# A tuned convolution block: first halves of all clips ahead of the second halves

### What is the reference?

```python
# x: (32, 128, 14, 14) f32, four clips of 8 frames
def _gn(v, G=32, eps=1e-05): ...    # (v - mean) / sqrt(var + eps) over 4 channels x 14 x 14

def _L0_conv_ref(x, W_weight):      # 5 taps over time, PAD_L = 4, 4 heads of 32 channels
    w_logits = einsum('tbc,oc->tbo', xt, W_weight).reshape(T, B, H, K)
    weights = softmax(w_logits, axis=-1)
    windows = stack([xpad[k:k + T] for k in range(K)], axis=-1)   # frames t-4 .. t
    return einsum('tbhrk,tbhk->tbhr', windows, weights)

def _L1_conv_ref(x, weight, bias, delta, coded):
    x_q = clip(round(x / 2**delta), -n, n - 1) * 2**delta         # per group of 16 channels
    return conv2d(x_q, weight, 3x3, padding 1) + bias

x = x + _L0_conv_ref(_gn(x), L0_conv_W_weight)
x = x + _L1_conv_ref(_gn(x), L1_conv_weight, L1_conv_bias, L1_conv_delta, L1_conv_coded)
```

### Which lines change?

The eight chunks are worked in the order 0, 2, 4, 6, 1, 3, 5, 7: the first halves of the four clips, then the four second halves. Loads, tap lists, counts of the semaphores and the stores follow that order, and the lists of steps of all engines are newly interleaved. The matrix that spreads the probabilities (`sel`) is widened by GpSimd and no longer by VectorE. VectorE takes the first statistics ahead of the tap weights. The store of the last pair is split: its first frame goes out from the queue of SyncE after its own addition, the second from ScalarE's. The diff, cut:

```diff
+ORDER = [0, 2, 4, 6, 1, 3, 5, 7]
...
-ROWS_BEFORE_MOMENTS = [[0, 0, 0, 1, 2], [2, 4, 4, 6, 6, 8, 8, 8]]
+ROWS_BEFORE_MOMENTS = [[0, 0, 0, 1, 2], [2, 4, 5, 5, 6, 7, 8, 8]]
 MOMENTS_BEFORE_MOMENTS = [[(0, 0), (1, 0), (2, 0), (3, 0), (4, 0)], [(5, 0), (5, 1), (5, 2), (5, 3), (5, 4), (5, 5), (5, 6), (5, 7)]]
 
-MOMENTS_BEFORE_TURN = [(3, 0), (4, 0), (5, 1), (5, 1), (5, 3), (5, 3), (5, 5), (5, 5)]
+MOMENTS_BEFORE_TURN = [(3, 0), (4, 0), (5, 1), (5, 1), (5, 2), (5, 4), (5, 5), (5, 6)]
...
+        def half(c):
+            return ORDER[c] % 2
+
+        def taps(c):
+            return len(TAP_ORDER[half(c)])
+
         def tap_count(c, j):
 
-            return (c // 2) * sum(NTAP) + (c % 2) * NTAP[0] + j + 1
+            return sum(taps(d) for d in range(c)) + j + 1
 
         def tap_buffer(c, j):
             return tap_ps[tap_count(c, j) % 2]
 
         def add_count(c, j):
 
-            return (c // 2) * (sum(NTAP) - 2) + (c % 2) * (NTAP[0] - 1) + ADDED[c % 2].index(j) + 1
-
-        def pool_adds(c):
-
-            return ADDED[c % 2][:-2] if c == CH - 1 else ADDED[c % 2]
+            return sum(taps(d) - 1 for d in range(c)) + ADDED[half(c)].index(j) + 1
+
+        def all_added(c):
+            return add_count(c, taps(c) - 1)
+
+        def product_buffer(c, j):
+            return prod[c % 2][ADDED[half(c)].index(j)]
 
         def first_frame(c, j):
 
-            return max(0, PAD_L - TAP_ORDER[c % 2][j] - HB * (c % 2))
+            return max(0, PAD_L - TAP_ORDER[half(c)][j] - HB * half(c))
 
         def cols(t, c, i=0, w=CW):
-            return t[:, c * CW + i * PX:c * CW + i * PX + w]
+            o = ORDER[c] * CW + i * PX
+            return t[:, o:o + w]
...
             for c in range(CH):
-                sp.dma_start(images(cols(x_sb, c)), x_d[:, c * HB:(c + 1) * HB, :]).then_inc(x_in[c], 16)
+                sp.dma_start(images(cols(x_sb, c)), x_d[:, ORDER[c] * HB:(ORDER[c] + 1) * HB, :]).then_inc(x_in[c], 16)
                 if c == 3:
                     sp.dma_start(wc_raw[:], w_conv.rearrange("o i h w -> o (i h w)")).then_inc(wc_in, 16)
             for c in range(CH):
                 for pair in range(2):
                     sp.wait_ge(finished, 2 * c + pair + 1)
-                    i = c * HB + 2 * pair
-                    sp.dma_start(out_d[:, i:i + 2, :], images(cols(x1_sb, c, 2 * pair, PAIR))).then_inc(stored, 16)
-            sp.wait_ge(stored, 2 * 16 * CH)
+                    i = ORDER[c] * HB + 2 * pair
+                    n = 1 if (c, pair) == (CH - 1, 1) else 2
+                    sp.dma_start(out_d[:, i:i + n, :], images(cols(x1_sb, c, 2 * pair, n * PX))).then_inc(stored, 16)
+            sp.wait_ge(stored, 16 * (2 * CH + 1))
...
             pe.wait_ge(warm_ready, 1)
+            keep_warm(8, first_bank)
+            tap_weight_transpose()
+            keep_warm(1, first_bank)
+            moments(0, 0)
             keep_warm(3, first_bank)
-            tap_weight_transpose()
-            keep_warm(6, first_bank)
-            moments(0, 0)
             small_transposes()
             keep_warm(2, first_bank)
             moments(0, 1)
-            keep_warm(5, first_bank)
-            token_logits(0, 0, 4)
+            keep_warm(3, first_bank)
+            token_logits(0, 0, 2)
+            keep_warm(1, first_bank)
+            token_logits(0, 2, 4)
+            keep_warm(4, first_bank)
+            moments(0, 2)
+            weight_transposes(0)
+            keep_warm(3, first_bank)
+            weight_transposes(1)
             keep_warm(2, first_bank)
-            weight_transposes(0)
-            moments(0, 2)
-            weight_transposes(1)
-            keep_warm(7, first_bank)
             token_logits(1, 0, 1)
-            weight_transposes(2)
+            keep_warm(1, first_bank)
             token_logits(1, 1, 2)
             turn_probabilities(0)
             token_logits(1, 2, 4)
+            keep_warm(2, first_bank)
+            weight_transposes(2)
             keep_warm(2, first_bank)
             moments(0, 3)
             keep_warm(1, first_bank)
             spread_tap(0, 0)
             spread_tap(0, 1)
-            keep_warm(6, conv_ps[1][:])
+            keep_warm(3, conv_ps[1][:])
             spread_tap(0, 2)
             count_fitting()
             keep_warm(2, conv_ps[1][:])
+            token_logits(2, 0, 1)
             turn_probabilities(1)
+            token_logits(2, 1, 2)
             spread_tap(0, 3)
-            token_logits(2, 0, 2)
             keep_warm(1, conv_ps[1][:])
+            token_logits(2, 2, 3)
+            keep_warm(1, conv_ps[1][:])
+            token_logits(2, 3, 4)
+            keep_warm(2, conv_ps[1][:])
             spread_tap(1, 0)
+            moments(0, 4)
+            keep_warm(1, conv_ps[1][:])
             spread_tap(1, 1)
-            keep_warm(2, conv_ps[1][:])
-            moments(0, 4)
-            token_logits(2, 2, 3)
-            spread_tap(1, 2)
-            token_logits(2, 3, 4)
-            keep_warm(3, conv_ps[1][:])
             pe.wait_ge(general_ready, 1)
             is_general = pe.value_load(general[:], min_val=0, max_val=1)
+            keep_warm(1, conv_ps[1][:])
+            moments(1, 0)
+            keep_warm(4, conv_ps[1][:])
+            spread_tap(1, 2)
+            token_logits(3, 0, 1)
+            turn_probabilities(2)
+            token_logits(3, 1, 2)
             spread_tap(1, 3)
-            keep_warm(3, conv_ps[1][:])
-            moments(1, 0)
+            token_logits(3, 2, 4)
             keep_warm(1, conv_ps[1][:])
-            spread_tap(1, 4)
-            keep_warm(2, conv_ps[1][:])
-            turn_probabilities(2)
-            token_logits(3, 0, 4)
             spread_tap(2, 0)
-            keep_warm(3, conv_ps[1][:])
             spread_tap(2, 1)
-            convolve(10)
+            keep_warm(1, conv_ps[1][:])
+            convolve(8)
             spread_tap(2, 2)
-            convolve(3)
-            token_logits(4, 0, 1)
+            convolve(4)
+            token_logits(4, 0, 2)
...
-            moments(1, 6)
-            convolve(45)
+            convolve(40)
             moments(1, 7)
-            convolve(65)
+            convolve(66)
...
+            def store_last():
+
+                act.wait_ge(finished, 2 * CH + 1)
+                i = (ORDER[CH - 1] + 1) * HB - 1
+                act.dma_start(out_d[:, i:i + 1, :], images(cols(x1_sb, CH - 1, HB - 1, PX))).then_inc(stored, 16)
 
...
+            def selection():
+
+                pool.wait_ge(sel_s_ready, 2)
+                pool.tensor_copy(sel[:].rearrange("p i k (h c) -> p (i k h) c", h=HEADS),
+                                 sel_s[:].rearrange("p i k h -> p (i k h)").unsqueeze(2).to_broadcast(
+                                     [P, 2 * NL, P // HEADS])).then_inc(sel_ready, 1)
...
             inverse_deviation(0, 0)
             shift(0, 0)
+            fixed_zeros()
             step_power()
+            limit_power()
             inverse_deviation(0, 1)
             shift(0, 1)
-            fixed_zeros()
-            limit_power()
+            selection()
             inverse_deviation(0, 2)
             shift(0, 2)
             inverse_deviation(0, 3)
             add_tap(0, 0)
+            add_tap(0, 2)
+            add_tap(0, 3)
+            shift(0, 3)
             pool.wait_ge(general_ready, 1)
             is_general = pool.value_load(general[:], min_val=0, max_val=1)
-            add_tap(0, 2)
-            shift(0, 3)
-            add_tap(0, 3)
-            add_tap(1, 1)
-            add_tap(1, 2)
             inverse_deviation(1, 0)
             scale(0)
             shift(1, 0)
+            add_tap(1, 0)
+            add_tap(1, 2)
+            quantise_general(0, 0)
             add_tap(1, 3)
-            quantise_general(0, 0)
-            add_tap(1, 4)
             inverse_deviation(0, 4)
-            shift(0, 4)
             add_tap(2, 0)
...
-            def selection():
-
-                dve.wait_ge(sel_s_ready, 2)
-                dve.tensor_copy(sel[:].rearrange("p i k (h c) -> p (i k h) c", h=HEADS),
-                                sel_s[:].rearrange("p i k h -> p (i k h)").unsqueeze(2).to_broadcast(
-                                    [P, 2 * NL, P // HEADS])).then_inc(sel_ready, 1)
...
-                a = c % 2
                 if j == 0 and c >= 2:
-                    dve.wait_ge(added, add_count(c - 2, NTAP[a] - 1))
-                k, f = TAP_ORDER[a][j], first_frame(c, j)
-                dst = images(cols(x1_sb, c) if j == FIRST[a] else prod[a][j][:])
-                frames = images(g_sb[:])[:, HB * c - PAD_L + k + f:HB * c - PAD_L + k + HB, :]
+                    dve.wait_ge(added, all_added(c - 2))
+                k, f = TAP_ORDER[half(c)][j], first_frame(c, j)
+                dst = images(cols(x1_sb, c) if j == FIRST[half(c)] else product_buffer(c, j)[:])
+                i = HB * ORDER[c] - PAD_L + k
+                frames = images(g_sb[:])[:, i + f:i + HB, :]
```

(260 more changed lines are left out.)

217 lines of the change are left out of this document (84 added, 133 removed).

### What does the profiler show before the change?

How to read it: one execution, slowest core, us unless ns; L and a number is a source line. 1 busy time by engine, 2 the same in 40 slices (tenths; PEclk the granted TensorE clock), 3 DMA queues, 4 the chain that set the end, 5 groups by cost and what they waited for, 6 DMA issues and landing times.

```text
span 102.3 us, 1933 instructions
## 1 busy us (share of the span) xinstructions
PE 93.7 (92%) x604; PEld 82.8 (81%) x604; DVE 79.7 (78%) x229; ACT 59.6 (58%) x153; POOL 61.5 (60%) x80
## 2 busy tenths in 40 slices
PE   0998999969779999999999999999999999999970
PEld 0253957447348999999999999999999999999950
DVE  1399999999999799998899995699588698422220
ACT  0400199988359987898695958496307909247000
POOL 6204485197889998998878999925649670040000
PEclk9999999999999999999999999999999999999999
DMA  1999920000000000020202022020400222040222
GB/s 35 314 354 371 334 83 3 0 6 0 0 0 0 6 6 0 0 79 0 85 0 78 17 71 76 0 82 0 158 6 0 88 79 79 3 153 13 76 79 79
DMA packets 8769, 7.19 MB, mean 70 GB/s; under 512 B 415, under 2 KB 8628, under 8 KB 8756
## 3 DMA queue, kind: packets, MB, share of 16 engines
q1 hardware_dynamic: 8720, 7.01, 21.5%
q10 hardware_dynamic: 36, 0.01, 0.1%
HBM read 3.81 MB, written 3.21 MB: 69 GB/s over the span
## 4 chain that ended last, share of the span: by engine, by line
PE 70%; DVE 24%; POOL 1%; issue 1%; DVEq 0%; POOLq 0%
PE conv_ps L345 49%; PE tap_ps L335 8%; DVE st L964 8%; PE front_ps L304 8%; DVE prod L1062 3%; PE turn_ps L317 2%; DVE x_sb L1062 2%; DVE w_lo L1110 2%; PE tap_ps L351 1%; PE turn_ps L286 1%; DVE rc L1034 1%; DVE front_ps L1039 1%; DVE mx L1018 1%; DVE dif L1023 1%; DVE sel L929 1%
## 5 line engine op out<-in xcount | busy, mean ns | idle before, releaser
L345 PE MATMUL conv_ps<-q,w_hi 128*128 128x364 f32 (+1 forms) x144 | 48.6, 337 | 0.0
L345 PE MATMUL conv_ps<-q,w_lo 128*128 128x364 f32 (+1 forms) x144 | 48.1, 334 | 0.0
L828 POOL TENSOR_TENSOR x_sb<-x_sb,prod 128x784 f32<-128x784 f32 (+3 forms) x26 | 38.6, 1485 | 7.1 <-DVE x_sb L1062 3.7
L345 PEld LDWEIGHTS conv_ps<-q,w_hi 128*128 128x128 f32 x144 | 27.2, 189 | 0.1
L345 PEld LDWEIGHTS conv_ps<-q,w_lo 128*128 128x128 f32 x144 | 27.3, 189 | 0.0
L780 POOL TENSOR_TENSOR rstd<-ve,neg_half 128x4 f32<-128x4 f32 (+1 forms) x13 | 15.1, 1160 | 18.1 <-DVE ve L1000 18.1
L1062 DVE TENSOR_TENSOR prod<-g_sb,tap_ps 128x784 f32<-128x784 f32 (+3 forms) x28 | 21.8, 784 | 1.9 <-ACT tap_ps L612 1.1
L593 ACT ACTIVATE u_int<-x_sb,sh,scl 128x196 int32<-128x196 f32 x32 | 16.6, 558 | 6.5 <-POOL sh L797 6.3
L335 PE MATMUL tap_ps<-rows,sel 128*128 128x392 f32 (+1 forms) x64 | 18.0, 357 | 0.0
L1082 DVE SCALAR_TENSOR_TENSOR x_sb<-conv_ps,bias_mean,x_sb 128x196 f32<-128x196 f32 x32 | 11.9, 413 | 7.6 <-PE conv_ps L345 7.6
L964 DVE BATCH_NORM_STATS2 st<-x_sb 128x6 f32<-128x392 f32 x32 | 17.1, 564 | 0.2
(11 more groups left out here) (72 smaller groups left out, 80.1 us busy)
## 6 DMA issues: line engine op xcount, KB each, us to landing
x_sb<-in_x_dram SPq DMA_DIRECT2D x8, 392.0 KB, 6.4
out_dram<-x_sb SPq DMA_DIRECT2D x16, 196.0 KB, 2.4
wc_raw<-in_L_conv_weight_dram SPq DMA_DIRECT2D x1, 576.0 KB, 6.5
wd_raw<-in_L_conv_W_weight_dram ACTq DMA_DIRECT2D x1, 10.0 KB
delta_row<-in_L_conv_delta_dram ACTq DMA_DIRECT2D x1, 0.0 KB
coded_row<-in_L_conv_coded_dram ACTq DMA_DIRECT2D x1, 0.0 KB
small_rows<-in_L_conv_bias_dram ACTq DMA_DIRECT2D x1, 0.5 KB
```

Source lines behind the costliest of these rows:

```text
L345: return pe.matmul(o, weights[:, dy * KS + dx, :], q[:, pair, r0 + dy - 1:r1 + dy - 1, c0 + 2 * (dx - 1):c1 + 2 * (dx - 1)], **flags)
L828: pool.tensor_tensor(xs, xs, prod[c % 2][j][:, f * PX:CW], ALU.add).then_inc(added, 1)
```

### How fast was the old version?

| What | Value |
|---|---|
| Median of three runs | 104.11 us (103.97 to 104.32) |
| Profiled execution | 103.98 us, of which the span of the profile is 102.3 us |
| TensorE matmuls (PE) | 93.7 us busy, 92% of the span |
| VectorE (DVE) | 79.7 us, 78% |
| ScalarE (ACT) | 59.6 us, 58% |
| GpSimd (POOL) | 61.5 us, 60% |
| Chain that ended last | PE 70%, DVE 24% |
| Granted TensorE clock | full in all slices |
| Additions on GpSimd | 26, 38.6 us |

### What was expected?

VectorE was taken to bound the start, TensorE the rest until the tail. Start gain 2.8, less 0.9 taps and 0.1 stalls, plus 0.1 store, made 1.9 us less: 102.2 us, range 100.9 to 104.0 us.

### Faster or slower?

Run time went down by 1.6%.

The changed kernel took 102.69 us (median of 102.24, 102.44, 102.94 and 106.07 us) against 104.18 us before: a ratio of 0.984, 95% interval 0.982 to 0.987, that is 1.6 us less.

A forecast was written before the change was run, and what follows sets the result against it.

The forecast's parts named there:

- The kernel is a start bounded by VectorE, then a stretch bounded by TensorE, then a tail: Whole kernel: VectorE chain to 33.46 us, TensorE alone to 98.95 us, then the last addition and store.
- The start gets 2.8 us shorter: Before the first convolution matmul: about 3.5 us off VectorE, taken as 2.8 us because some turns into waits.
- the fewer columns of the second chunk's products: VectorE before the convolution: four products over 1,960 columns replace five over 3,920, 2.3 us less.
- The selection matrix leaves VectorE, 0.73 us, and 0.5 us of idle time go: VectorE's start: matrix widening gone, 0.73 us; 0.5 us counted of 1.77 us idle for tap weights before first statistics.
- TensorE gets 0.9 us of tap matmuls back: TensorE's stretch: half the second chunk's taps come later, five full taps at 0.36 us against half that, costing 0.9 us.
- Four full chunks in a row fit beside TensorE: Second part: VectorE about 9.1 and GpSimd about 9.2 of 10 us busy, fitting barely.
- The 0.1 us of stalls: Second part: allowance of 0.1 us for TensorE waiting while four full chunks follow one another.
- the strongest rival: Second halves overload VectorE and GpSimd; TensorE waits about 1 us for each of three chunks, 105.1 us; slower overall 0.11.
- The split store is worth 0.1 us: Tail: last store waits for one frame and carries half the bytes, about 0.1 us off 3.3 us.

### Why was the prediction right, and where its terms were off?

The main cause, outright: the first convolution matmul starts 2.68 us earlier (30.78 against 33.46 us), because VectorE, the engine that bounds the time until then, reaches the second variance of the first chunk, and the probabilities of the third right behind it, 2.42 us earlier (27.31 against 29.73 us). About 0.67 us of that come from the start, 1.75 us from two products of the second chunk that were moved behind the variance. The last 0.26 us lie behind the variance, where TensorE's own list with its filler matmuls ended last in the kernel before and quantisation does now. The move pays only together with the new order. With the order kept and the two products put back, the kernel took 104.6 us, as long as the kernel before (104.2 us). With the natural order kept and the two products moved, it took 108.2 us: four full products with a scaling by ScalarE in between then stand between the variance and the convolution. TensorE, full from the start of the convolution on, then gave back 1.06 us, and 1.6 us remained (ratio 0.984; 102.69 us in the median).

Point by point:

- **The kernel is a start bounded by VectorE, then a stretch bounded by TensorE, then a tail.** Right. The changed kernel divides the same way: 30.78, 66.55 and 3.37 us, with no wait of TensorE in the second part.
- **The start gets 2.8 us shorter (out of about 3.5 us counted).** Measured 2.68 us. The forecast took 2.3 us of these 3.5 from the fewer columns of the second chunk's products. As product time that was nearly right: in the kernel before the five products took 4.8 us (0.94, 1.83 and 2.06 us), in the changed one the four take 2.7 us (0.76, 0.96 and 1.02 us). The reason given was incomplete: fewer columns ahead of the convolution shorten the start only as far as they leave the stretch ahead of the second variance, since quantisation, which ends 3.4 us after the variance's start, is what the first convolution matmul then waits for. The prediction did not ask where in the list the products stand. The kernel with the short products put back ahead of the variance shows the price. In two runs in which x came equally late (VectorE waited for it up to 8.29 and 8.34 us) it was 1.7 us: 104.86 us with the products ahead of the variance, 103.12 us with them behind it; the products themselves are 1.44 us of that. So the closeness of 2.8 and 2.68 us is in part luck. With the short products ahead of the variance the convolution started 0.26 us earlier than in the kernel before, and about 1.0 us earlier by an estimate that takes out the 0.76 us by which that run was late before these products; 0.67 us of this is the start, so the fewer columns by themselves were worth about 0.35 us and not 2.3.
- **The selection matrix leaves VectorE, 0.73 us, and 0.5 us of idle time go.** Amount too large, attribution wrong. The kernel before with only the first statistics ahead of the tap weights and the matrix on GpSimd took 103.4 us, 0.75 us less (ratio 0.993). With the matrix on VectorE again, but ahead of the first statistics, the changed kernel took 102.5 us (102.37 to 103.12): the statistics then start at 4.14 us, against 3.99 us in the changed kernel and 5.31 us before. The early place of the statistics brings the gain, not GpSimd's help; and the statistics can't start before x arrives, at 3.99 to 4.30 us in four of the traces.
- **TensorE gets 0.9 us of tap matmuls back.** Right: along the chain the tap matmuls take 8.81 us from the convolution's start on, against 7.90 before, 0.91 us more. The whole stretch is 1.06 us longer. The convolution's 288 matmuls take 50.50 against 49.85 us, 0.65 us more, and the small matmuls of logits, probabilities and statistics 7.24 against 7.74 us, 0.50 us less. The forecast had neither, and why a convolution matmul takes 2 ns more is not settled.
- **Four full chunks in a row fit beside TensorE, VectorE at about 9.1 and GpSimd at about 9.2 of 10.** They fit, with more room than that: 8.7 and 8.3 us of 10 between 60 and 70 us, and from 60 to 90 us 24.3 and 20.2 of 30. The 0.1 us of stalls did not come. So the strongest rival, waits of 1 us for each of the last three quantised chunks and 105.1 us, did not happen.
- **The split store is worth 0.1 us.** It is worth nothing that shows. From the last matmul to the end of the span it is 3.37 us with the split store, 3.37 us with one store, and 3.35 us before. The second frame's store can be issued only after the second addition, at 98.14 us, and the undivided one waits for that same addition; so only the smaller size could help. It did not: the last store of 98 KB took 2.1 us from issue to landing, and the undivided one of 196 KB, in the kernel with one store, about 2.2 us (0.37 us of issue and 1.8 us of waiting). The Trainium skill, "DMA: Bandwidth & Descriptors", section "Anatomy of one DMA — SWDGE (gpsimd) path", gives a fixed part of about 2.0 us that does not scale with the size, for transfers issued by GpSimd. The stores here are issued by other engines, and 2.1 and 2.2 us for one and two frames agree with such a fixed part.

The sum of the prediction, 2.8 - 0.9 - 0.1 + 0.1 = 1.9 us, stands against 2.68 - 1.06 - 0.02 = 1.60 us in the span of the profiled runs and 1.62 us between the means that the ratio compares (102.54 against 104.16 us). The start is 0.12 us less than forecast and TensorE's stretch 0.06 us longer than taps and stalls together; the 0.1 us of the store were not there.

### What carries over to other kernels?

- In a statically ordered pipeline, ask of each saved operation whether it stood ahead of the one result that the next engine waits for. Here the same short products cost 1.7 us of kernel time when they stood ahead of the variance.
- An order of work and the lists made for it are one change. Here the order with the old lists took 116 to 118 us, the new lists in the old order 117 us, and the two moved products in the old order 108 us, against 104 us before and 102.7 us for order and lists together. So a half that loses does not condemn the pair.
- Before an operation is handed to another engine, look for a wait on its own engine: the matrix fitted into 1.57 us of waiting for x.

### What did the runs show of the hardware?

- **A few waits of TensorE cost more than themselves.** In the kernel with the two products moved in natural order TensorE waited 0.8 and 0.45 us around 28 us, then 1.9 us at 32 us, and from 33 to 39 us its granted clock was 0.50, that is 1.2 GHz of 2.4: a matmul of 364 columns took 0.50 us in place of 0.34. In the changed kernel with natural order TensorE waited 2.0 us up to 33.3 us, 2.0 us up to 49.0 us and 4.5 us up to 58.4 us, and the clock behind and between these waits was lower (PE, PEld, DVE, ACT, POOL, clock, DMA):

```profile
33.00:36.00 3.00, 2.71 (x8) 2.30 (x9) 2.42 (x8) 1.90 (x7) 2.71 (x3) 0.55 0.01 3
50.00:62.00 12.00, 7.51 (x27) 7.06 (x26) 4.92 (x13) 7.30 (x19) 7.51 (x7) 0.66 0.06 18
```

A part of that kernel's 117 us is this. The changed kernel itself has one wait of 1.4 us at 26 us and kept 1.00. The Trainium skill, "TensorE: Matmul & The Clock Gate", section "What's actually happening", describes throttling as the default state that activity releases; these traces agree, by the 0.50 after the waits and the 1.00 in a full stretch.
- **The loads of x now set part of the start, and they vary.** VectorE waited 1.9 us for x in the changed kernel, 2.6 us with the two products put back, 2.0 us in the kernel before with the early statistics and the matrix on GpSimd, and 0.9 us (with the matrix in the gap ahead) with the matrix on VectorE; none before. One such wait, 0.94 us at 7.35 us, stands in a run whose convolution started 0.71 us later than the changed kernel's (31.49 us), and which took 0.6 us or more longer than the other two of its kernel (103.12 against 102.37 and 102.51 us). The changed kernel's times spread over 0.7 us (102.24 to 102.94), where the kernel before had 0.35 us (103.97 to 104.32). This fits the waits; that they are the cause of the spread was not shown.
- **GpSimd widened the matrix of 1,280 columns in 1.25 us,** where VectorE took 0.83 us, at a time when it had 0.78 us to wait afterwards all the same.
